# Attention output bias: added by GpSimd to the reloaded x, or by a three-row matmul

## Chip, cores, metric

One core of one Trainium2 chip runs the whole program. The metric is the device time of one execution in microseconds (us), the median of three runs. A profiled execution shows the core's engines: TensorE (PE, with its weight loads PEld), VectorE (DVE), ScalarE (ACT), GpSimd (POOL) and SyncE (SP), which issues the DMAs.

## What is computed

A small vision tower over 32 samples of 128 tokens and one class token, 1024 wide: a token stage, attention, an adapter feed-forward layer, an attention of channels, and a quantized feed-forward layer, each with a residual. The change touches the end of the first attention alone:

```python
def _L0_attn_ref(x, Wqk_w, Wqk_b, Wv_w, Wv_b, Wo_w, Wo_b):
    ...
    out = jnp.transpose(out, (0, 2, 1, 3)).reshape(b, n, H * E)
    return out @ Wo_w.T + Wo_b
...
h = h + _L0_attn_ref(_layernorm(h, axis=-1), L0_attn_Wqk_w, ..., L0_attn_Wo_w, L0_attn_Wo_b)
```

So each sample's new x is the old x, plus the projected attention output, plus a bias row of 1024 numbers that is the same for every token.

## The kernel before

The kernel is written by hand: each engine has its own program, and semaphores order them. `attend_phase` has a setup block and then a software pipeline over the 32 samples. In the pipeline every engine runs a list of stages in a fixed order; a stage's number says how many samples ahead of or behind the current step i it works. `pipeline` writes the first 8 and the last steps out and runs steps 8 to 27 in a hardware loop of two steps a turn. The lists of TensorE, VectorE and GpSimd, in the order in which each engine takes them:

```python
pipeline(pe, [(project, 0), (out_project, -2), (turn_p, -1), (mean_x, -3), (score0, 0), (values, -1),
              (score1, 0), (turn_o, -1)], 8, 28)
pipeline(pool, [(pow0, 2), (pow1, -2)], 8, 28)
pipeline(dve, [(norm_a, 2), (o_low, -2), (x_low, 1), (low_1, -3), (keep, 0), (residual, -2), (mean_out, -3),
               (stats_1, -2), (norm_o, -1), (softmax, 0)], 8, 28)
```

One sample passes through the stages like this. SP loads x (`load`); VectorE and GpSimd find its mean and its inverse deviation (`norm_a`, `pow0`); ScalarE normalizes it, VectorE splits it in two float16 parts (`x_low`, L1114), SP turns them by transposing DMAs. TensorE projects to q, k and v (`project`, L936 and L941), 72 matmuls; then scores, exponentials and values. `norm_o` (L1119 to L1128) on VectorE divides the attention output by its sum: L1123 takes the matmul result from PSUM, L1126 is a reciprocal, and L1128 multiplies two operands that both lie in SBUF, `o2` and `rs`. TensorE turns the result (`turn_o`, L991) as the last thing of a step; `project` of the next sample is queued behind it. Then the result is split in two again (`o_low`) and TensorE projects it (`out_project`, L997 to L1000) into the PSUM tile y: for each half of 512 columns three float16 matmuls of 128 rows, and a fourth, bfloat16, whose left side is a 3x128 tile of ones and whose right side is `bo3`, the scaled bias as a sum of three bfloat16 rows. `residual` on VectorE (L1087) computes y times a scale plus `x0r`, a second copy of the sample's x that SP's `reload` brings (two buffers, in the tile that the profile calls w_ffn). `stats_1` and `pow1` (VectorE L880 to L886, GpSimd L1062 to L1066) then find the mean and the inverse deviation of that new x, which ScalarE uses in `norm_1`.

In the setup block VectorE makes the three bias rows (L771, L774 to L778): a scaled copy, then twice a rounding to bfloat16 and the subtraction of what was rounded, then a last rounding. SP moves them to three partitions (L719). Behind them VectorE has L780, which waits for ScalarE's L846. `bo`, the bias spread over all 128 partitions, is loaded already in the kernel before (L715).

Of the kernel before, what the change touches and what calls it, by code (L numbers as in the profile page):

```python
# [21 lines left out]
BF16 = mybir.dt.bfloat16  # L22
I32 = mybir.dt.int32
F16 = mybir.dt.float16
ALU = mybir.AluOpType
# [3 lines left out]
P = 128  # L29
B, T, N, D = 32, 128, 64, 1024  # L30
# [43 lines left out]
def after(eng, sem, count):  # L74

    if not isinstance(count, int) or count > 0:
        eng.wait_ge(sem, count)
# [11 lines left out]
def pipeline(eng, stages, head, tail, total=B, unroll=2):  # L89

    offsets = [offset for _, offset in stages]

    def step(turn, k, static):
        for stage, offset in stages:
            if not static or 0 <= unroll * turn + k + offset < total:
                stage(unroll * turn + k + offset, turn + (k + offset) // unroll, (k + offset) % unroll)

    for i in range(-max(offsets), head):  # L100
        step(i // unroll, i % unroll, True)
    with eng.Fori(head // unroll, tail // unroll) as turn:
        for k in range(unroll):
            step(turn, k, False)
    for i in range(tail, total - min(offsets)):
        step(i // unroll, i % unroll, True)
# [541 lines left out]
def attend_phase(nc, w, ident, carried, dram):  # L648

    with ExitStack() as ctx:  # L650
        def sb(name, shape, dt=F32):
            return ctx.enter_context(nc.sbuf_tensor("at_" + name, shape, dt))

        def ps(name, shape):
            return ctx.enter_context(nc.psum_tensor("at_" + name, shape, F32))

        SC = HD ** 0.5 * HEADS ** 0.5
        bo = sb("bo", [P, D])
# [13 lines left out]
        yun, ysc, uun, cb = sb("yun", [P, 1]), sb("ysc", [P, 1]), sb("uun", [P, 1]), sb("cb", [P, 2, HEADS])  # L672
# [7 lines left out]
        xT = sb("xT", [P, KT, P])  # L680
        pair16 = xT[:].rearrange("p a b -> p (a b)").bitcast(F16).rearrange("p (k a b) -> p k a b", k=2, a=KT)
        eo, kus, kb = sb("eo", [P, 2]), sb("kus", [P, 2]), sb("kb", [P, 2])
        bo3, ones3 = sb("bo3", [3, D], BF16), sb("ones3", [3, P], BF16)
        wpair = sb("wpair", [P, 2, 2, KT, P], F16)
        wvp = sb("wvp", [P, 2, KT, P + 2 * HEADS], F16)
        wop = sb("wop", [P, 2, D], F16)
# [8 lines left out]
        y = ps("y", [P, D])  # L695

        with ExitStack() as sub:
            s = Sems(nc, sub, "ac")
            clsb = w["up"][:, 0, :]
            rest = w["up"][0:1, 1, :]  # L700
            piece = w["up"][0:1, 2:4, :].rearrange("a b d -> a (b d)").bitcast(BF16)[:, 0:3 * D]                                        .rearrange("a (k d) -> a k d", k=3)

            def tmp(name, shape):
                return sub.enter_context(nc.sbuf_tensor("at_" + name, shape, F32))
# [4 lines left out]
            with nc.Block() as block:  # L709
                @block.sync  # L710
                def _(sp):
                    sp.dma_start(clsb, dram["cls"].rearrange("a b d -> (a b d)").partition_broadcast(P)).then_inc(s["cls"], 16)
                    sp.dma_start(bqk[:], dram["bqk"].rearrange("(h c) -> h c", c=2)).then_inc(s["in"], 16)
                    sp.dma_start(bv[:].rearrange("p h e -> p (h e)"), dram["bv"].partition_broadcast(P)).then_inc(s["in"], 16)
                    sp.dma_start(bo[:], dram["bo"].partition_broadcast(P)).then_inc(s["in"], 16)  # L715
                    sp.wait_ge(s["in"], 48)
                    sp.wait_ge(s["pieces"], 1)
                    for k in range(3):
                        sp.dma_start(bo3[k:k + 1, :], piece[:, k, :]).then_inc(s["bo3"], 16)  # L719
                    sp.wait_ge(s["bo3"], 48)  # L720

                @block.gpsimd
                def _(pool):
# [12 lines left out]
                def _(dve):  # L736
# [4 lines left out]
                    dve.memset(mone[:], -1.0)  # L741
                    dve.memset(ones_row[:], 1.0)
                    dve.memset(ones[:], 1.0)
                    dve.memset(ones3[:], 1.0)
                    dve.memset(vall[:, :, HD, :], 1.0)
                    dve.memset(vcs[:], 1.0)
                    dve.memset(vc[:], 1.0).then_inc(s["ones"], 1)
# [4 lines left out]
                    go = Chain(dve, s["dve"])  # L752
# [15 lines left out]
                    go(dve.tensor_scalar(vscale[:], vscale[:], V_TOP, None, ALU.mult))  # L768
                    dve.tensor_scalar(vun[:], bound[:], 1.0 / V_TOP, None, ALU.mult)
                    go(dve.tensor_scalar(yun[:], wmb[:], bound[:], 1.0 / (V_TOP * W_TOP * SC), ALU.mult, ALU.mult))  # L770
                    go(dve.reciprocal(ysc[:], yun[:]))  # L771
                    go(dve.tensor_scalar(usv[:], unscale[:], vscale[:], None, ALU.mult))
                    dve.tensor_scalar(bvs[:], bv[:], vscale[:], None, ALU.mult)
                    go(dve.tensor_scalar(rest, bo[0:1, :], ysc[0:1, :], None, ALU.mult))  # L774
                    for k in range(2):
                        go(dve.tensor_copy(piece[:, k, :], rest))
                        go(dve.tensor_tensor(rest, rest, piece[:, k, :], ALU.subtract))
                    dve.tensor_copy(piece[:, 2, :], rest).then_inc(s["pieces"], 1)  # L778
                    dve.wait_ge(s["whi"], 1)
                    dve.scalar_tensor_tensor(wpair[:, 1], w["wqkv"][:, 0:2], wscale[:, 0:1], wpair[:, 0], ALU.mult, ALU.subtract)  # L780
                    dve.scalar_tensor_tensor(wvp[:, 1, :, 0:P], w["wqkv"][:, 2], wscale[:, 0:1], wvp[:, 0, :, 0:P],
# [66 lines left out]
        with ExitStack() as sub:  # L848
            def sb2(name, shape, dt=F32):
                return sub.enter_context(nc.sbuf_tensor("at_" + name, shape, dt))  # L850
            s = Sems(nc, sub, "at")

            x0, x0r = ([w["down"][:, 4 * n + 2 * k:4 * n + 2 * k + 2, :].rearrange("p a b -> p (a b)") for k in range(2)]
                       for n in range(2))
# [20 lines left out]
            aoTh, aoTl = sb2("aoTh", [P, P], F16), sb2("aoTl", [P, P], F16)  # L875
# [12 lines left out]
            with nc.Block() as block:  # L888
# [34 lines left out]
                def _(pe):  # L923
# [69 lines left out]
                    def out_project(b, turn, k):  # L993
                        pe.wait_ge(s["aoTl"], b + 1)
                        for half in range(2):
                            cols = slice(half * 512, half * 512 + 512)
                            pe.matmul(y[:, cols], aoTh[:], wop[:, 0, cols], start=True, stop=False)  # L997
                            pe.matmul(y[:, cols], aoTh[:], wop[:, 1, cols], start=False, stop=False)
                            pe.matmul(y[:, cols], aoTl[:], wop[:, 0, cols], start=False, stop=False)
                            last = pe.matmul(y[:, cols], ones3[:], bo3[:, cols], start=False, stop=True)  # L1000
                        last.then_inc(s["y"], 1)
                    pe.wait_ge(s["ones16"], 1)
                    pipeline(pe, [(project, 0), (out_project, -2), (turn_p, -1), (mean_x, -3), (score0, 0), (values, -1),
# [53 lines left out]
                @block.gpsimd  # L1057
                def _(pool):
                    def pow1(b, turn, k):
                        pool.wait_ge(s["l1_ve"], b + 1)  # L1060
                        after(pool, s["xl1"], b)
                        pool.tensor_tensor(rstd18[:], ve1[:], mhalf[:], ALU.pow).then_inc(s["rstd18"], 1)  # L1062
                        pool.wait_ge(s["rstd18"], b + 1)
                        pool.tensor_tensor(nb1[:], mv1[:, 0:1], rstd18[:], ALU.mult).then_inc(s["nb1p"], 1)
                        pool.wait_ge(s["nb1p"], b + 1)
                        pool.tensor_tensor(nb1[:], nb1[:], mone[:], ALU.mult).then_inc(s["nb1"], 1)  # L1066

                    def pow0(b, turn, k):
                        pool.wait_ge(s["ln_ve"], b + 1)
                        after(pool, s["xl"], b)  # L1070
                        pool.tensor_tensor(rstd8[:], ve[:], mhalf[:], ALU.pow).then_inc(s["rstd8"], 1)
                        pool.wait_ge(s["rstd8"], b + 1)
                        pool.tensor_tensor(nb0[:], mv[:, 0:1], rstd8[:], ALU.mult).then_inc(s["nb0p"], 1)
                        pool.wait_ge(s["nb0p"], b + 1)
                        pool.tensor_tensor(nb0[:], nb0[:], mone[:], ALU.mult).then_inc(s["nb0"], 1)
                    pipeline(pool, [(pow0, 2), (pow1, -2)], 8, 28)

                @block.vector
                def _(dve):
# [2 lines left out]

                    def residual(b, turn, k):
                        dve.wait_ge(s["y"], b + 1)
                        dve.wait_ge(s[f"x0r_{k}"], 16 * (turn + 1))
                        after(dve, s[f"stored{k}"], 16 * turn)
                        dve.scalar_tensor_tensor(x1[k][:], y[:], yun[:], x0r[k][:], ALU.mult, ALU.add).then_inc(s["x1"], 1)  # L1087

# [68 lines left out]
        with ExitStack() as sub:  # L1157
            def sb2(name, shape, dt=F32):
                return sub.enter_context(nc.sbuf_tensor("am_" + name, shape, dt))
            s = Sems(nc, sub, "am")  # L1160
# [816 lines left out]
def tower_program(nc, x, cls_tok, log_dt, lam, wqk, bqk, wv, bv, wo, bo, worg, down, up, keys, wq, eta,  # L1977
# [6 lines left out]
    with ExitStack() as ctx:  # L1984
# [19 lines left out]
        with ExitStack() as sub:  # L2004
            w["wqkv"] = sub.enter_context(nc.sbuf_tensor("w_wqkv", [P, 3, KT, P], F32))
            w["wq"], w["wk"], w["wv"] = (w["wqkv"][:, j] for j in range(3))
            for name, shape in (("wrouter", [P, KT, P]), ("wo", [P, D]), ("keys", [P, EXPERTS])):
                w[name] = sub.enter_context(nc.sbuf_tensor("w_" + name, shape, F32))
            weight_phase(nc, w, ident, {"wqk": wqk, "wv": wv, "wrouter": wq, "wo": wo, "keys": keys, "org": worg,
                                        "w1": w1, "w3": w3})  # L2010
            attend_phase(nc, w, ident, carried, {"cls": cls_tok, "bqk": bqk, "bv": bv, "bo": bo,
                                                 "x0": x0_dram, "x1": x1_dram, "xp": xp_dram, "down": down, "up": up})
# [25 lines left out]
```

## Time and profile before

| | us |
|---|---|
| median of 3 runs (2074.95 to 2075.63) | 2075.4 |
| the profiled execution's own time | 2072.45 |
| its span in the trace | 2070.5 |
| PE busy | 1729.3 (84%) |
| DVE busy | 1497.8 (72%) |
| ACT busy | 831.4 (40%) |
| POOL busy | 266.3 (13%) |

The attention pipeline takes the stretch from about 361 to 816 us of the span. The shares above are means over stages of very different kinds, so what matters for the change is read from rows of that stretch, below. A busy PE is not PE at its peak, as matmuls overlap; the granted clock (PEclk, 1.00 for 2.4 GHz and 0.50 for 1.2 GHz) says at which of its levels it ran.

### The profile page before, as it was taken

How to read it: one execution, taken by the hardware profiler on the slowest of the kernel's cores; microseconds unless marked ns; L12 is line 12 of the kernel's file. 1: busy time of each engine (PE TensorE's matmuls, PEld its weight loads, DVE VectorE, ACT ScalarE, POOL GpSimd, SP SyncE). 2: the span in 40 equal slices, each digit the busy share in tenths (PEclk: the TensorE clock that was granted, in tenths of full speed). 3: DMA queues.
4: the chain of work that ended last, by engine and by line, in shares of the span. 5: the costliest groups of instructions: out<-in, count | busy, mean ns of one | idle time of the engine just before them, and what ended most of it. 6: DMA issues, size and time to landing. Idle time of an engine off the chain costs nothing. (4 is left out here: it accounts for less than half of the span.)

```text
span 2070.5 us, 36299 instructions
## 1 busy us (share of the span) xinstructions
PE 1729.3 (84%) x13783; PEld 1139.1 (55%) x13844; DVE 1497.8 (72%) x3108; ACT 831.4 (40%) x1337; POOL 266.3 (13%) x294
## 2 busy tenths in 40 slices
PE   2576653799999996837999999999999999999953
PEld 1465542687877784415555555555555555556411
DVE  7998276577777775372778778787787877878754
ACT  6589271566666663030223232232322323223220
POOL 1555000122222220000000000000000000000000
PEclk7688866798888886668999999999999999999966
DMA  1134641576666663304244242432423324234110
GB/s 43 41 102 102 193 183 42 144 206 189 194 202 187 186 186 121 75 10 107 47 98 82 73 101 56 96 84 68 101 60 93 90 62 101 63 90 97 40 48 13
DMA packets 333642, 211.10 MB, mean 102 GB/s; under 512 B 282104, under 2 KB 303872, under 8 KB 333568
## 3 DMA queue, kind: packets, MB, share of 16 engines
q1 hardware_dynamic: 333264, 209.97, 39.2%
q8 instruction: 48, 0.79, 0.2%
q10 hardware_dynamic: 304, 0.13, 0.1%
q14 instruction: 26, 0.21, 0.0%
HBM read 75.50 MB, written 67.44 MB: 69 GB/s over the span
## 5 line engine op out<-in xcount | busy, mean ns | idle before, releaser
L1717 ACT ACTIVATE tw_q<-tw_yb 128x1024 bf16<-128x1024 f32 x32 | 33.8, 1057 | 430.8 <-DVE tw_yb L1504 430.8
L1729 POOL TENSOR_TENSOR tw_s<-tw_v,tw_mhalf 128x1 f32<-128x1 f32 x32 | 48.6, 1519 | 758.2 <-DVE tw_v L1515 758.2
L936 PE MATMUL at_qkv<-at_xT,at_wpair 128*128 128x128 f16 x1024 | 104.9, 284 | 26.5 <-DMA at_xT<-w_ffn 22.2
L1598 PE MATMUL tw_h<-w_w,tw_qT 128*128 128x512 bf16 x482 | 113.8, 390 | 13.1 <-DMA tw_qT<-tw_q 5.9
L1666 PE MATMUL tw_h<-w_w,tw_q2T 128*128 128x512 bf16 x481 | 114.1, 392 | 12.2 <-DMA tw_q2T<-tw_q 10.3
L1575 PE MATMUL tw_ubank<-w_ffn 128*128 128x128 f16 x512 | 90.4, 224 | 38.9 <-DMA w_ffn<-xp_scratch 36.8
L936 PEld LDWEIGHTS at_qkv<-at_xT,at_wpair 128*128 128x128 f16 x1024 | 94.6, 134 | 31.0 <-issue 27.5
L1689 ACT ACTIVATE tw_hb<-tw_hb 128x1024 f32<-128x1024 f32 x32 | 33.8, 1057 | 158.4 <-DVE tw_hb L1785 158.4
L1654 PE MATMUL tw_y<-w_ffn,tw_uTh 128*128 128x512 f16 x256 | 97.2, 380 | 0.0
L1587 PE MATMUL tw_y<-w_ffn 128*128 128x512 f16 x256 | 97.0, 379 | 0.0
L1588 PE MATMUL tw_y<-w_ffn 128*128 128x512 f16 x256 | 97.0, 379 | 0.0
L1589 PE MATMUL tw_y<-w_ffn 128*128 128x512 f16 x256 | 97.0, 379 | 0.0
L1587 PE MATMUL tw_y<-w_ffn,tw_xT 128*128 128x512 f16 x256 | 97.0, 379 | 0.0
L1588 PE MATMUL tw_y<-w_ffn,tw_xT 128*128 128x512 f16 x256 | 97.0, 379 | 0.0
L1589 PE MATMUL tw_y<-w_ffn,tw_xT 128*128 128x512 f16 x256 | 97.0, 379 | 0.0
L1656 PE MATMUL tw_y<-w_ffn,tw_uTl 128*128 128x512 f16 x256 | 97.0, 379 | 0.0
L1655 PE MATMUL tw_y<-w_ffn,tw_uTh 128*128 128x512 f16 x256 | 97.0, 379 | 0.0
L1598 PEld LDWEIGHTS tw_h<-w_w,tw_qT 128*128 128x128 bf16 x512 | 51.1, 100 | 75.8 <-DMA tw_qT<-tw_q 12.4
L1666 PEld LDWEIGHTS tw_h<-w_w,tw_q2T 128*128 128x128 bf16 x512 | 51.3, 100 | 74.7 <-DMA tw_q2T<-tw_q 10.8
L1576 PE MATMUL tw_ubank<-w_ffn 128*128 128x128 f16 x512 | 90.4, 224 | 0.0
L1577 PE MATMUL tw_ubank<-w_ffn 128*128 128x128 f16 x512 | 90.3, 224 | 0.0
L1829 DVE TENSOR_SCALAR tw_sums<-tw_rrs 1x1 f32 (+1 forms) x32 | 4.5, 141 | 118.2 <-PE tw_ubank L1636 118.2
(566 smaller groups left out, 5110.9 us busy)
## 6 DMA issues: line engine op xcount, KB each, us to landing
w_ffn<-x_scratch SPq DMA_DIRECT2D x64, 512.0 KB, 4.3
x_scratch<-tok_st SPq DMA_DIRECT2D x64, 256.0 KB, 4.2
x_scratch<-w_ffn SPq DMA_DIRECT2D x32, 512.0 KB, 3.1
xp_scratch<-w_ffn SPq DMA_DIRECT2D x32, 512.0 KB, 3.1
tw_x<-x_scratch SPq DMA_DIRECT2D x32, 512.0 KB, 4.6
out<-tw_ob SPq DMA_DIRECT2D x32, 512.0 KB, 5.0
wt_w<-in_L_ffn_w SPq DMA_DIRECT2D x16, 512.0 KB, 5.3
wt_org<-in_L_ffn_W_org SPq DMA_DIRECT2D x8, 512.0 KB, 3.7
```

Source lines behind the costliest of these rows:

```text
L936: pe.matmul(out, l, r, start=(kt == 0 and part == 0), stop=False)
L1575: pe.matmul(ubank[:, j, :], hi, xT[odd][:, kt, :], start=(kt == 0), stop=False)
L1576: pe.matmul(ubank[:, j, :], hi, xT[odd][:, KT + kt, :], start=False, stop=False)
L1577: last = pe.matmul(ubank[:, j, :], lo, xT[odd][:, kt, :], start=False, stop=(kt == KT - 1))
L1587: pe.matmul(y[:, cols], xT[odd][:, kt, :], hi, start=(kt == 0), stop=False)
L1588: pe.matmul(y[:, cols], xT[odd][:, kt, :], lo, start=False, stop=False)
L1589: pe.matmul(y[:, cols], xT[odd][:, KT + kt, :], hi, start=False, stop=False)
L1598: last = pe.matmul(h[:, cols], qT[:, kt, :], w["w1"][:, kt, cols], start=(kt == 0), stop=(kt == KT - 1))
L1654: pe.matmul(y[:, cols], uTh[:, j, :], hi, start=False, stop=False)
L1655: pe.matmul(y[:, cols], uTh[:, j, :], lo, start=False, stop=False)
L1656: last = pe.matmul(y[:, cols], uTl[:, j, :], hi, start=False, stop=(j == RT - 1))
L1666: last = pe.matmul(h[:, cols], q2T[:, kt, :], w["w3"][:, kt, cols], start=(kt == 0), stop=(kt == KT - 1))
```

## The change

The fourth matmul of each half goes, and with it `bo3`, `ones3` and all that makes them in the setup block. GpSimd gets a third stage, which adds `bo` to the reloaded x in place, and `residual` waits for that in place of the reload itself. The stage works on sample i-1 in step i, so one step ahead of `residual`.

```diff
-        bo3, ones3 = sb("bo3", [3, D], BF16), sb("ones3", [3, P], BF16)
...
-                    sp.wait_ge(s["pieces"], 1)
-                    for k in range(3):
-                        sp.dma_start(bo3[k:k + 1, :], piece[:, k, :]).then_inc(s["bo3"], 16)
-                    sp.wait_ge(s["bo3"], 48)
...
-                    dve.memset(ones3[:], 1.0)
...
-                    go(dve.reciprocal(ysc[:], yun[:]))
...
-                    go(dve.tensor_scalar(rest, bo[0:1, :], ysc[0:1, :], None, ALU.mult))
-                    for k in range(2):
-                        go(dve.tensor_copy(piece[:, k, :], rest))
-                        go(dve.tensor_tensor(rest, rest, piece[:, k, :], ALU.subtract))
-                    dve.tensor_copy(piece[:, 2, :], rest).then_inc(s["pieces"], 1)
...
-                            pe.matmul(y[:, cols], aoTl[:], wop[:, 0, cols], start=False, stop=False)
-                            last = pe.matmul(y[:, cols], ones3[:], bo3[:, cols], start=False, stop=True)
+                            last = pe.matmul(y[:, cols], aoTl[:], wop[:, 0, cols], start=False, stop=True)
...
-                    pipeline(pool, [(pow0, 2), (pow1, -2)], 8, 28)
+                    def bias(b, turn, k):
+                        pool.wait_ge(s[f"x0r_{k}"], 16 * (turn + 1))
+                        pool.tensor_tensor(x0r[k][:], x0r[k][:], bo[:], ALU.add).then_inc(s["xb"], 1)
+                    pipeline(pool, [(pow0, 2), (pow1, -2), (bias, -1)], 8, 28)
...
-                        dve.wait_ge(s[f"x0r_{k}"], 16 * (turn + 1))
+                        dve.wait_ge(s["xb"], b + 1)
```

## Rows read from the trace of the kernel before

**Rows 1.** The page's granted TensorE clock in 40 slices of the span.

```profile
PEclk7688866798888886668999999999999999999966
```

**Rows 2.** Stretches; columns: us, busy time and count per engine, PEclk, DMA share, GB/s.

```profile
430.48:442.12 11.64, 11.24 (x138) 9.21 (x138) 10.25 (x27) 8.66 (x18) 3.22 (x6) 0.99 0.71 219
442.12:455.26 13.14, 12.75 (x137) 10.57 (x137) 10.22 (x27) 9.89 (x20) 3.22 (x6) 0.88 0.84 247
591.76:605.19 13.43, 12.95 (x137) 10.82 (x137) 10.25 (x27) 9.17 (x19) 3.22 (x6) 0.87 0.67 200
605.19:619.06 13.87, 12.86 (x137) 10.71 (x137) 10.39 (x27) 8.70 (x19) 3.43 (x6) 0.88 0.63 186
...
592.08:595.49 3.41, 3.41 (x34) 3.41 (x34) 3.26 (x12) 3.38 (x11) 0.40 (x1) 0.50 0.42 151
...
605.73:609.14 3.41, 3.18 (x31) 3.18 (x32) 2.91 (x12) 3.41 (x12) 0.08 (x1) 0.50 0.28 114
```

**Rows 3.** Line L991 (turn_o): duration min/median/max, first and last start.

```profile
L991 PE MATMUL at_y<-ident,at_ao x32: 327/329/476, 390.6 to 807.9; 128*128 128x128 f32 x32
```

**Rows 4.** Waits from 420 to 800 us: total, times, longest us.

```profile
DVE w_ffn L1087 <- PE at_y L1000: 38.8, 27, 1.5
...
PE at_y L991 <- DVE at_ao L1128: 8.4, 27, 0.3
```

**Rows 5.** Timeline of one step, chosen rows: start, duration, engine, line, operation.

```profile
598.29 0.38 PE L999 MATMUL at_y<-at_wop,at_aoTl 128*128 128x512 f16 x1
...
598.61 0.38 PE L1000 MATMUL at_y<-at_bo,at_ones 3*128 3x512 bf16 x1
...
598.92 0.39 PE L997 MATMUL at_y<-at_wop,at_aoTh 128*128 128x512 f16 x1
...
599.37 0.38 PE L999 MATMUL at_y<-at_wop,at_aoTl 128*128 128x512 f16 x1
...
599.68 0.39 PE L1000 MATMUL at_y<-at_bo,at_ones 3*128 3x512 bf16 x1
...
599.99 1.09 PE L948 MATMUL at_big<-ident,w_wqkv 128*128 128x128 f32 x8
600.10 1.28 DVE L1087 SCALAR_TENSOR_TENSOR w_ffn<-at_y,at_yun,w_ffn 128x1024 f32<-128x1024 f32 x1 [1.34 <-PE at_y L1000]
...
604.41 0.19 POOL L1066 TENSOR_TENSOR at_nb<-at_nb,at_mone 128x1 f32<-128x1 f32 x1
...
604.85 0.29 DVE L1128 TENSOR_TENSOR at_ao<-at_o,at_rs 128x128 f32<-128x128 f32 x1
...
605.20 0.33 PE L991 MATMUL at_y<-ident,at_ao 128*128 128x128 f32 x1 [0.31 <-DVE at_ao L1128]
...
605.96 1.89 PE L936 MATMUL at_qkv<-at_xT,at_wpair 128*128 128x128 f16 x16 [0.44 <-issue]
```

**Rows 6.** Token stage, 128x1024 products on GpSimd, 128x2048 ones on VectorE: line summaries, timelines.

```profile
L199 POOL TENSOR_TENSOR tok_f<-tok_wswap,tok_a x8: 1904/3387/11632, 82.8 to 206.3; 128x1024 f32<-128x1024 f32 x8
...
L351 DVE TENSOR_TENSOR tok_ee<-tok_ee,tok_ph x8: 2290/2298/4006, 63.4 to 191.8; 128x2048 f32<-128x2048 f32 x8
...
204.42 1.90 POOL L199 TENSOR_TENSOR tok_f<-tok_wswap,tok_a 128x1024 f32<-128x1024 f32 x1
...
205.32 3.15 DVE L351 TENSOR_TENSOR tok_xn<-tok_xn,tok_xs 128x2048 f32<-128x2048 f32 x1 [4.50 <-ACT tok_xs L268]
```

**Rows 7.** Timeline of the same attention step a little later.

```profile
609.06 1.22 DVE L1114 TENSOR_TENSOR w_ffn<-at_xl,w_ffn 128x1024 f16<-128x1024 f32 x1
609.06 1.62 POOL L1071 TENSOR_TENSOR at_rstd<-at_ve,at_mhalf 128x1 f32<-128x1 f32 x1 [4.47 <-DVE at_ve L886]
```

**Rows 8.** Timeline of the setup block: VectorE, ScalarE.

```profile
334.68 0.73 DVE L774 TENSOR_SCALAR w_ffn<-at_bo,at_ysc 1x1024 f32<-1x1024 f32 x1
...
339.98 2.33 DVE L780 SCALAR_TENSOR_TENSOR at_wpair<-w_wqkv,at_wscale,at_wpair 128x2048 f16<-128x2048 f32 x1
...
335.89 1.13 ACT L846 ACTIVATE at_wop<-w_wo,at_wscale 128x1024 f16<-128x1024 f32 x1
```

More of the change, by code:

```diff
@@ L699, in attend_phase @@
             clsb = w["up"][:, 0, :]
-            rest = w["up"][0:1, 1, :]
-            piece = w["up"][0:1, 2:4, :].rearrange("a b d -> a (b d)").bitcast(BF16)[:, 0:3 * D]                                        .rearrange("a (k d) -> a k d", k=3)
             def tmp(name, shape):
```

## Prediction, made before the changed kernel ran

> **What bounds the kernel now.** I began with the page's clock line: in the slices of the attention pipeline TensorE is granted 7 to 9 tenths of full speed [rows 1], so the stage runs at a mix of both levels. I then cut the pipeline into steps, from one `turn_o` to the next. Over all 32 samples a step takes (807.9 - 390.6) / 31 = 13.46 us [rows 3]. TensorE is busy for nearly all of each; VectorE for 10.3 of 13.4 us [rows 2]. The waits show how the engines are tied together: VectorE waits for y ahead of `residual` (1.4 us each time), and TensorE waits for L1128 ahead of `turn_o` (0.3 us) [rows 4]. In one step read in order of time [rows 5], the ring is: `project`, `out_project`, `turn_p`, scores, values, then VectorE's L1128, `turn_o`, and the next `project` behind it in TensorE's queue. L1128 starts at 604.85, `turn_o` follows its end at once. Whatever delays L1128 delays the next sample by as much.
>
> One more thing sets the step. The step from 430.48 ran at full clock and took 11.64 us; the next has a stretch at 0.50, which is 1.2 GHz, and took 13.14 us [rows 2]. That stretch lies on the start of `project` and costs 13.14 - 11.64 = 1.5 us. In the two loop steps shown it falls there too: TensorE is busy in 3.41 and 3.18 of its 3.41 us. What preceded the fall was the thin end of a step: narrow value matmuls, scores, the wait for L1128. The two stretches start 605.73 - 592.08 = 13.65 us apart, and the two steps around them last 13.43 + 13.87 = 27.30, twice 13.65 [rows 2]: in the loop the steps and the low stretches keep pace.
>
> **What goes.** (1) Two bias matmuls per sample. From the last float16 matmul of the first half to the first of the second it is 598.92 - 598.29 = 0.63 us; two neighbours within a half are about 0.22 us apart ((599.37 - 598.92) / 2) [rows 5], so the first half gives back 0.41. After the second half, L999 at 599.37 is followed by `turn_p` at 599.99, 0.62 us; without L1000 that is between 0.22 and the 0.31 that L1000 itself shows before `turn_p`: 0.31 to 0.40 saved. Together 0.72 to 0.81 us a step, on the ring; I take 0.77. `residual` gains the same, as VectorE idles 1.34 us before it.
>
> (2) In the setup block L774 to L778 keep VectorE from 334.68 to 339.98. L780 behind them needs ScalarE's L846, which ends at 335.89 + 1.13 = 337.02 [rows 8]. So L780 moves from 339.98 to about 337.05: 2.9 us. VectorE ends this block and the pipeline starts behind it, so this counts in full; the three DMAs of SP were done beside it and count nothing.
>
> **What comes.** GpSimd adds 128x1024 floats, in each step right behind L1066. The nearest row is the same shape in the token stage: 1.90 us undisturbed [rows 6]. The new instruction waits for a reload that landed a step earlier, so it starts when L1066 ends, 604.41 + 0.19 = 604.60, or up to 0.1 later. GpSimd's own queue has room: `pow0` behind it waits 4.47 us for VectorE anyway [rows 7]. `residual` uses the sum a step later, so its new wait is never the last. No queue of SP is changed.
>
> The price is on VectorE. In the token stage a VectorE product that takes 2.29 us took 3.15 when a GpSimd product had begun before it: GpSimd ran from 204.42 to 206.32, VectorE began at 205.32, and the lengthening of 0.86 means that it got going at 206.18, shortly before GpSimd ended; the longest of that line is 4.00, a lengthening of 1.71 [rows 6]. The other way round, at 609.06 GpSimd's small power waits for VectorE's L1114 and takes 1.62 us [rows 7]. So two-operand instructions of the two engines that read SBUF exclude each other, and the first one holds. L1128 has two SBUF operands. It starts at 604.85, 0.25 us after L1066 ends. If the bias addition is first, L1128 can start at about 604.60 + 1.90 - 0.14 = 606.36 and up to 0.1 later: 1.5 to 1.6 us late, I take 1.55. That is the lower end, from an undisturbed row; the upper end by the lengthening of 1.71 is near it. The Trainium skill ("SBUF — State Buffer", Who interferes with whom) says the same with a condition that the rows here do not test by themselves: a VectorE instruction with two SBUF inputs contends with a GpSimd instruction that reads SBUF, one with a single SBUF input does not; by that `residual`, whose y is in PSUM, never blocks. The same notes ("GPSIMD Engine Reference", Elementwise side-by-side cycle accounting) give 4497 ns for an addition of 2048 floats a partition; halved, that is an estimate of 2.25 us in place of the row's 1.90, and 0.35 us more on each step where nothing else hides it.
>
> So without the clock a step changes by -0.77 + 1.55 = +0.78 us.
>
> **What the clock gives back.** TensorE would then wait 0.31 + 1.55 = 1.9 us ahead of `turn_o`. A low stretch that lies on a wait costs nothing, and on work it costs half its time: up to 0.9 us of the 1.5 can come back, more than the 0.78. Whether it does depends on where the stretch falls. The low stretches of the loop keep a distance of 13.65 us. If they keep it, a step that is longer pushes the next stretch earlier into the step, out of `project` and into the wait, until step and distance agree again. So I expect loop steps to stay at 13.65, and the steps written out, with 13.1 to 13.3 us and one of 11.64, to come up to it as well: from a mean of 13.46 to 13.65, 0.19 x 31 = +5.9 us. The bounds for a step are -0.1 (0.78 less 0.9) and +0.78, and above it if the stretches grow.
>
> Sum: +5.9 - 2.9 = +3.0 us. The profiled execution took 2072.45, 2.95 below the median of the runs; I add the difference to the median: 2075.4 + 3.0 = 2078.4, or +0.14%. By the bounds this case spans 2072 to 2085.
>
> **Rivals.** *The wait is paid in full* (the slower side). If the low stretches don't move into the wait, or a second one follows because TensorE now does less in each step, nothing of the 1.55 is given back: 31 x 0.78 = +24, less 2.9: 2096.5. For it: in the written-out steps the stretches don't keep pace with the steps, and a longer wait is itself what precedes a fall. Against it: 27.30 us for two loop steps is exactly the stretches' pace. It decides from where more than 0.1 to 0.2 us of the 0.78 stays in every step. If GpSimd also needs the 2.25 us, 31 x 0.35 = 11 more come on top.
>
> *L1128 comes first.* The margin is 0.25 us. If GpSimd takes longer than that to start the addition, or if VectorE's path is shifted by it, L1128 holds and the addition runs beside the two reductions of `softmax`, which read PSUM. The gain of 0.77 then stands: 31 x 0.77 = 24, and 2.9 from the setup: 2048.6. For it: 0.25 us is little, and the loop's register arithmetic stands before the new wait. Against it: every step shows nearly the same margin, both paths start from the same moved y, and GpSimd's instructions follow each other within 0.1 us.
>
> *The change does less than it says*: the matmuls were covered by a wait anyway. Then TensorE would idle somewhere between `out_project` and `turn_o` before y counts; the only such wait is the 0.31 us for L1128, behind the values that `out_project` delays. I give it no chance of its own; its time lies within the other cases.
>
> **How the numbers follow.** Forecast 0.55, wait paid in full 0.25, L1128 first 0.20. A measurement of this kernel can tell about 0.2%, 4.2 us, from no change, so "same" is 2071.2 to 2079.6. The forecast's own range lies mostly there: of its 0.55, 0.39 is same, 0.15 slower, 0.01 faster. The second case is slower but for 0.01, the third faster. That makes faster 0.21, same 0.40, slower 0.39. The range leaves out the third case and reaches over the second with some room: 2070 to 2101.
>
> **What would show it.** L1128 at about 1.8 us in place of 0.29, the new GpSimd row at 1.9 us right behind L1066, and about 1.9 us of waiting ahead of `turn_o` show the block. Loop steps that average 13.65 and low stretches that begin before `project` show the clock's part; 14.4 us shows that it gave nothing back. L1128 still at 0.29 and steps below 13 show the third case. L780 right behind L846 shows the setup. The forecast is wrong if a step moves by more than 0.3 us either way, or if the addition takes another time than the token stage's products.

## The result and the profile after

The changed kernel takes 2114.15 us (median of 5 runs, 2113.62 to 2116.29) against 2075.4 us (5 runs, 2073.01 to 2076.45): a ratio of 1.0193, 95% interval 1.0179 to 1.0207. It is 39 us slower; the forecast was 2078.4, and the range ended at 2101, below the 2107.5 that the prediction's own rival with the longer addition comes to (2096.5 + 11). The profiled execution took 2116.29 us, 43.8 more than the one shown before.

The attention pipeline as one stretch, after and then before (columns as in [rows 2]):

```profile
352.30:858.70 506.40, 412.67 (x4304) 368.12 (x4304) 385.83 (x832) 285.86 (x575) 174.79 (x223) 0.78 0.57 165
```

```profile
356.00:817.00 461.00, 418.12 (x4368) 346.10 (x4368) 329.00 (x832) 282.82 (x575) 100.41 (x192) 0.85 0.64 182
```

The pipeline grew by 506.4 - 461.0 = 45.4 us, which is all of the 43.8 us and 1.6 more. TensorE has 64 matmuls less; VectorE is "busy" 57 us longer with the same number of instructions; the granted clock fell from 0.85 to 0.78.

One step in order of time (chosen rows; they answer to [rows 5]; L1116, L977 and L922 are the L1128, L991 and L936 of before):

```profile
593.32 0.19 POOL L1051 TENSOR_TENSOR at_nb<-at_nb,at_mone 128x1 f32<-128x1 f32 x1
593.47 2.35 POOL L1063 TENSOR_TENSOR w_ffn<-w_ffn,at_bo 128x1024 f32<-128x1024 f32 x1
593.53 0.20 DVE L1114 RECIPROCAL at_rs<-at_o 128x8 f32<-128x8 f32 x1
593.77 2.19 DVE L1116 TENSOR_TENSOR at_ao<-at_o,at_rs 128x128 f32<-128x128 f32 x1
...
596.02 0.47 PE L977 MATMUL at_y<-ident,at_ao 128*128 128x128 f32 x1 [2.21 <-DVE at_ao L1116]
...
596.82 0.39 PE L922 MATMUL at_qkv<-at_xT,at_wpair 128*128 128x128 f16 x2 [0.33 <-issue]
```

GpSimd starts the addition 0.30 us ahead of L1116, near the 0.25 forecast, and L1116, 0.29 us of work, stands there for 2.19. The matmul of `turn_o` waits 2.21 us for it, where it waited 0.31. The same over all samples, by line (min/median/max in ns, first and last start):

```profile
L1063 POOL TENSOR_TENSOR w_ffn<-w_ffn,at_bo x32: 2338/2344/2354, 380.2 to 848.2; 128x1024 f32<-128x1024 f32 x32
```

```profile
L1116 DVE TENSOR_TENSOR at_ao<-at_o,at_rs x32: 292/2191/2202, 387.2 to 848.6; 128x128 f32<-128x128 f32 x32
```

```profile
L977 PE MATMUL at_y<-ident,at_ao x32: 472/474/477, 387.5 to 850.8; 128*128 128x128 f32 x32
```

A step takes (850.8 - 387.5) / 31 = 14.95 us, against 13.46 [rows 3]. The last row holds something more: `turn_o` takes 472 to 477 ns, in every step, where its median was 329. It now always runs at the lower clock. Two loop steps of the changed kernel, two low stretches in them (a low stretch is time at a granted clock of 0.50), and the low stretch that comes next (columns as in [rows 2]):

```profile
596.02:612.14 16.12, 13.73 (x135) 12.24 (x135) 12.27 (x27) 9.03 (x18) 5.73 (x7) 0.71 0.57 170
612.14:626.74 14.60, 12.20 (x135) 11.01 (x135) 12.17 (x27) 8.92 (x18) 5.52 (x7) 0.85 0.58 169
595.71:602.53 6.82, 6.19 (x55) 5.90 (x56) 6.02 (x14) 3.43 (x11) 2.60 (x4) 0.50 0.09 35
...
609.36:616.18 6.82, 5.01 (x45) 4.62 (x46) 6.61 (x15) 4.80 (x13) 3.13 (x5) 0.50 0.35 108
626.42:633.25 6.83, 6.21 (x55) 5.93 (x56) 6.04 (x14) 3.42 (x11) 2.61 (x4) 0.50 0.09 35
```

Each low stretch is now 6.82 us long, twice the one of [rows 2]. The one from 595.71 begins as the wait ends and covers `project` from its start; the one from 609.36 begins 2.8 us ahead of `turn_o`, at about the beginning of the wait, and still reaches 4.0 us past it. Their starts are 13.65 us and then 17.06 us apart (609.36 - 595.71, 626.42 - 609.36), where those of before kept 13.65.

In the setup, what answers to [rows 8]:

```profile
336.63 2.35 DVE L766 SCALAR_TENSOR_TENSOR at_wpair<-w_wqkv,at_wscale,at_wpair 128x2048 f16<-128x2048 f32 x1 [2.50 <-ACT at_wop L832]
```

VectorE waits 2.50 us for ScalarE there, and the line stands at 336.63 instead of 339.98: 3.35 us earlier, near the forecast of 2.9.

### The profile page after: what moved, and what is told of

It is laid out like the page before. It is cut to its first block and busy times, and to the rows that moved or that the text cites. A ratio compares the mean times of both kernels' runs of the same rounds, so it can differ in the third digit from the quotient of the medians.

```text
span 2114.6 us, 36272 instructions
## 1 busy us (share of the span) xinstructions
PE 1730.9 (82%) x13780; PEld 1163.3 (55%) x13780; DVE 1549.6 (73%) x3100; ACT 834.5 (39%) x1337; POOL 340.6 (16%) x326
## 5 line engine op out<-in xcount | busy, mean ns | idle before, releaser
L922 PE MATMUL at_qkv<-at_xT,at_wpair 128*128 128x128 f16 x1024 | 113.4, 298 | 24.9 <-DMA at_xT<-w_ffn 22.1
L1586 PE MATMUL tw_h<-w_w,tw_qT 128*128 128x512 bf16 x512 | 121.6, 393 | 12.6 <-DMA tw_qT<-tw_q 7.0
L1654 PE MATMUL tw_h<-w_w,tw_q2T 128*128 128x512 bf16 x512 | 119.9, 389 | 10.3 <-DMA tw_q2T<-tw_q 10.3
L922 PEld LDWEIGHTS at_qkv<-at_xT,at_wpair 128*128 128x128 f16 x1024 | 102.5, 141 | 29.6 <-issue 27.0
```

Source lines behind the costliest of these rows:

```text
L922: pe.matmul(out, l, r, start=(kt == 0 and part == 0), stop=False)
L1586: last = pe.matmul(h[:, cols], qT[:, kt, :], w["w1"][:, kt, cols], start=(kt == 0), stop=(kt == KT - 1))
L1654: last = pe.matmul(h[:, cols], q2T[:, kt, :], w["w3"][:, kt, cols], start=(kt == 0), stop=(kt == KT - 1))
```

## The experiments

The theory after this profile: the addition holds the read side of SBUF that L1116 needs for its second operand, TensorE's queue stands for as long, and the clock adds to it. The rivals: TensorE, with less to do, falls to the lower clock whatever GpSimd does; or the new wait and GpSimd's longer queue cost the time.

**The addition between the two power stages** (`early`).

```diff
-                    pipeline(pool, [(pow0, 2), (pow1, -2), (bias, -1)], 8, 28)
+                    pipeline(pool, [(pow0, 2), (bias, -1), (pow1, -2)], 8, 28)
```

> The addition stands between the two power stages of GpSimd instead of behind them, nothing else is changed. Theory (the addition holds the SBUF read that L1116 needs): GpSimd now adds while VectorE evicts from PSUM and normalizes, no VectorE instruction with two SBUF operands meets it, L1116 goes back to 0.29 us, and the saving of the matmuls and the setup stands: 2040 to 2052 us. Rival (the clock: TensorE has less to do in each step and so runs longer at 1.2 GHz, whatever GpSimd does): the second low stretch stays, about 2105 to 2115. Rival (the new wait of residual on the sum, or GpSimd's longer queue): 2105 or more, with the wait in front of L1075.

Measured: 2060.83 us, ratio to the kernel before 0.9941 (0.992 to 0.9963). GpSimd and VectorE in one step:

```profile
591.14 2.35 POOL L1063 TENSOR_TENSOR w_ffn<-w_ffn,at_bo 128x1024 f32<-128x1024 f32 x1
```

```profile
592.16 0.23 DVE L1084 SCALAR_TENSOR_TENSOR at_cs<-at_small,at_uun,at_cb 128x16 f32 x1 [1.03 <-PE at_small L927]
592.32 0.44 DVE L1087 SCALAR_TENSOR_TENSOR at_vall<-at_small,at_usv,at_bvs 128x128 f32 x1
593.35 1.28 DVE L1075 SCALAR_TENSOR_TENSOR w_ffn<-at_y,at_yun,w_ffn 128x1024 f32<-128x1024 f32 x1 [0.59 <-PE at_y L985]
```

The addition takes the same 2.35 us, and runs beside VectorE instructions whose tensor inputs are one in PSUM and one in SBUF, at their old durations (the third of them, L1075, only for its first 0.14 us); L1116 is back at 0.29 us. So moving one instruction in one queue is worth some 53 us, and makes the change a gain of 0.6%. The rivals of the clock and of the new wait fall as the main cause, as TensorE's work and the new wait are the same here. The gain is smaller than expected: 2060.83 lies above 2040 to 2052.

**No bias at all** (`nobias`): the third stage of GpSimd is left out, and `residual` waits for the reload.

> Leaves the output bias out altogether: no matmul, no addition, residual waits for the reload as before. Theory: 2040 to 2052 us, as the removal by itself saves 0.77 us a step and 3 us in the setup; it is the floor that a hidden addition can reach. Rival clock: about 2105 to 2115, as TensorE's work is the same as in the changed kernel.

Measured: 2050.76 us, 0.9901 (0.9868 to 0.9934), inside the expected range and 10 us below `early`. The step is (790.1 - 385.8) / 31 = 13.04 us on the mean, and 13.13 in `early`. Against before, the removal alone gives 13.46 - 13.04 = 0.42 us a step, not 0.77. A written-out step, two loop steps, a stretch in them, and another loop step:

```profile
398.20:408.95 10.75, 10.35 (x136) 9.20 (x136) 9.92 (x27) 8.15 (x18) 3.23 (x6) 1.00 0.77 187
582.40:595.90 13.50, 13.32 (x137) 12.16 (x135) 10.36 (x26) 9.33 (x20) 3.22 (x6) 0.75 0.69 204
595.90:609.89 13.99, 13.57 (x137) 12.14 (x135) 10.41 (x26) 8.79 (x19) 3.44 (x6) 0.74 0.65 187
594.26:601.08 6.82, 6.66 (x56) 6.11 (x56) 5.35 (x15) 5.58 (x13) 1.61 (x4) 0.50 0.55 172
531.25:542.21 10.96, 10.46 (x136) 9.20 (x136) 9.98 (x27) 8.44 (x18) 3.22 (x6) 1.00 0.66 203
```

At full clock a written-out step went from 11.64 to 10.75, by 0.89; that is one step of each kernel. The two loop steps take 27.49 us, as before (27.30): their low stretch is now 6.82 us long, and what the matmuls gave back went there. Most loop steps are like these two; a few run at full clock, as the last one shown; these and the written-out steps make the 0.42 on the mean. The clock as rival was not empty: it takes a part of the gain, though it does not make the loss.

**One operand of L1116 in PSUM** (`rs_in_psum`).

```diff
-            rs, rstd8 = sb2("rs", [P, HEADS]), sb2("rstd8", [P, 1])
+            rs, rstd8 = small[:, 136:144], sb2("rstd8", [P, 1])
...
```

> The changed kernel, with the reciprocal of the sums (8 columns) kept in PSUM, so that L1116 has one operand in SBUF and one in PSUM; the addition stays where it was. If two operands in SBUF are what blocks: L1116 at 0.3 us beside the addition, no wait of 2 us ahead of turn_o, 2040 to 2055 us (the addition may then meet the small two-operand instructions of softmax and shift them by about 1 us, which VectorE has idle). If any VectorE instruction that reads SBUF is blocked by GpSimd: L1116 still at 2.2 us and 2110 to 2116.

Measured: 2059.92 us, 0.9927 (0.9905 to 0.9949). The addition and, from VectorE's timeline, L1116 beside it:

```profile
601.67 2.35 POOL L1063 TENSOR_TENSOR w_ffn<-w_ffn,at_bo 128x1024 f32<-128x1024 f32 x1
```

```profile
602.33 0.29 DVE L1116 TENSOR_TENSOR at_ao<-at_o,at_small 128x128 f32<-128x128 f32 x1
```

Here L1116 starts 0.66 us into the addition and takes 0.29 us; it takes no longer in any of the 32 samples. Eight columns in another memory undo the loss, though 2059.92 again lies above the range expected (2040 to 2055). The same run has the opposite case: L1126, a maximum over eight columns that reads `cs` and `top`, both in SBUF, and takes 0.17 us by its median, starts 0.38 to 0.93 us before the addition's end in ten samples and takes 0.40 to 0.95 us there. The longest, with the addition that it waits for:

```profile
408.85 2.34 POOL L1063 TENSOR_TENSOR w_ffn<-w_ffn,at_bo 128x1024 f32<-128x1024 f32 x1
...
410.26 0.95 DVE L1126 TENSOR_TENSOR at_top<-at_cs,at_top 128x8 f32<-128x8 f32 x1
```

This is the condition of the Trainium skill ("SBUF — State Buffer", Who interferes with whom): a VectorE instruction with two SBUF inputs contends with a GpSimd instruction that reads SBUF, and one with a single SBUF input does not. The rows of before could not test it by themselves, and this run agrees: L1116 takes 0.29 us with one SBUF input, where it took 2.19 with two.

**Another operand pattern** (`bcast`).

```diff
-                        pool.tensor_tensor(x0r[k][:], x0r[k][:], bo[:], ALU.add).then_inc(s["xb"], 1)
+                        wide = x0r[k][:].rearrange("p (a c) -> p a c", a=32)
+                        pool.tensor_tensor(wide, wide, bo[:, 0:32].unsqueeze(2).to_broadcast([P, 32, 32]), ALU.add).then_inc(s["xb"], 1)
```

> The changed kernel, with the second operand of the addition read with a step of zero, 32 values each 32 times, as in the token stage's products (it adds 32 columns of the bias, so the output is another). If the operand's pattern is why the addition takes 2.35 us where the token stage's products take 1.90: 1.90 us, L1116 at 1.75, and a step 0.45 us shorter before the clock; by the prediction's step the low stretches would then go into the wait, loop steps of 13.65 and 2075 to 2085 us. If the clock gives nothing back: 14.4 us a step and 2095 to 2102. If the duration is not the pattern's: 2.35 us and 2112 to 2116.

Measured: 2089.68 us, 1.0077 (1.0057 to 1.0097), between the two ranges expected for 1.90 us. The lines of the addition and of the blocked product (L1117 in this kernel), and two steps, one written out and one of the loop:

```profile
L1064 POOL TENSOR_TENSOR w_ffn<-w_ffn,at_bo x32: 1908/1910/1912, 380.8 to 824.6; 128x1024 f32<-128x1024 f32 x32
...
L1117 DVE TENSOR_TENSOR at_ao<-at_o,at_rs x32: 292/1721/1769, 387.7 to 824.9; 128x128 f32<-128x128 f32 x32
```

```profile
415.56:429.22 13.66, 11.84 (x135) 10.74 (x135) 11.62 (x27) 8.59 (x19) 5.08 (x7) 0.87 0.76 186
571.40:585.75 14.35, 13.39 (x135) 12.08 (x135) 11.24 (x27) 8.92 (x18) 5.08 (x7) 0.74 0.57 165
```

With one operand standing still for 32 elements the addition takes the 1.90 us of the token stage's products, whose operands are broadcast too; with two full rows it takes 2.35. With 1.91 five written-out steps ahead of the loop take 13.65 to 13.66 us, the length forecast, each with one low stretch of 3.41 us. There the clock does what the prediction said. The loop steps do not hold it: the mean over all is (826.7 - 388.1) / 31 = 14.15. So even with the duration that the prediction used, the kernel would have been 0.8% slower.

**Half the bias** (`half`): `[:, 0:512]` on all three operands of the addition, so the bias of the other 512 columns is left out.

> The changed kernel, with only the first 512 columns of the bias added (the other half of it is left out), so that the addition and with it the block are about half as long. If the price is the block's length: addition about 1.2 us, L1116 about 1.1 us, that is 0.8 to 0.9 us late against 1.9. If the clock gives back a short wait, as the prediction says, steps stay at 13.4 to 13.7 and the time is 2068 to 2080; if a wait is paid in full from its first tenth, the step is that of the kernel without bias, 13.04, plus 0.85: 13.9 and about 2077 to 2082; if the loss were not the block's length, 2110 or more.

Measured: 2068.92 us, 0.9972 (0.9962 to 0.9982). The lines of the addition and of L1116, and two loop steps:

```profile
L1063 POOL TENSOR_TENSOR w_ffn<-w_ffn,at_bo x32: 1263/1266/1273, 381.4 to 805.9; 128x512 f32<-128x512 f32 x32
...
L1116 DVE TENSOR_TENSOR at_ao<-at_o,at_rs x32: 292/1111/1125, 388.2 to 806.7; 128x128 f32<-128x128 f32 x32
```

```profile
592.91:606.29 13.38, 12.07 (x135) 10.82 (x136) 11.09 (x27) 9.31 (x19) 4.44 (x7) 0.87 0.67 201
606.29:620.22 13.93, 12.09 (x136) 10.81 (x136) 11.20 (x27) 8.78 (x19) 4.65 (x7) 0.88 0.64 188
```

L1116 has a median of 1.11 us, 0.82 late, and the two loop steps take 27.31 us, as in the kernel before. At this size the clock does give the wait back in these loop steps, as the prediction had it for 1.55.

**The addition alone** (`add_alone`): the kernel before with the changed kernel's `bias` stage put in as it is, `residual` waiting for it, and the matmuls kept.

> The kernel before with the matmuls and the setup kept, and the addition put in beside them, in the changed kernel's place (so the bias is added twice). It prices the addition without the removal. If removal and addition simply add up: the changed kernel plus what the removal alone gave, 2114 + 21 = 2135, L1128 at 2.2 us in every step, step about 15.3 to 15.7. If the addition costs little where TensorE keeps its eight bias matmuls' worth of work (clock as the cause): 2080 to 2100.

Measured: 2141.83 us, 1.0323 (1.0306 to 1.0341), a step of (880.5 - 391.7) / 31 = 15.77 us. Removal and addition nearly add up: 67 us for the addition, and 27.7 less with the matmuls and their setup gone, where the removal alone gave 21. (The bias matmuls that it keeps are two a sample, not the eight that the expectation names.) But the block is not in every step at its full length; the line of the product (L1131 here), and one low stretch:

```profile
L1131 DVE TENSOR_TENSOR at_ao<-at_o,at_rs x32: 292/1805/2199, 391.4 to 879.2; 128x128 f32<-128x128 f32 x32
```

```profile
641.05:651.29 10.24, 8.84 (x71) 8.21 (x71) 8.07 (x18) 5.70 (x13) 5.73 (x7) 0.50 0.20 65
```

The product is 1.51 us late by its median, and yet a step is 15.77 - 13.46 = 2.31 us longer than before. Low stretches of 6.82 and 10.24 us come here although TensorE has all its matmuls.

**Unread matmuls in the wait** (`fill_after`): nine matmuls of 128x512 in float16, on constant weights, into a PSUM tile that is free there, ahead of `turn_o`; nothing reads their result.

> The changed kernel, with nine matmuls of 128x512 in float16 on constant weights put in ahead of turn_o, whose result nobody reads; they take about 1.9 us at full clock and lie in the wait for L1116. The block stays: L1116 at 2.2 us. If the low stretches cost the rest of the loss: they vanish or get shorter, steps of 12.8 to 13.4 and 2045 to 2065 us although TensorE does more. If the clock costs nothing, because TensorE waits anyway: 2112 to 2120.

Measured: 2088.09 us, 1.0067 (1.005 to 1.0084), a step of 14.17 us. The blocked product (L1121 here) still takes 2.2 us, and `turn_o` (L982) no longer follows it at once:

```profile
598.15 2.20 DVE L1121 TENSOR_TENSOR at_ao<-at_o,at_rs 128x128 f32<-128x128 f32 x1
...
598.93 2.92 PE L976 MATMUL at_big<-at_wpair 128*128 128x512 f16 x8
601.69 0.27 PE L982 MATMUL at_y<-ident,at_ao 128*128 128x128 f32 x1
```

More work on TensorE made the changed kernel 26 us faster. The granted clock from the first to the last `turn_o` went from 0.78 to 0.86, so at least 0.8 of the 14.95 us is the clock. The step did not fall to 13.4, as was expected at the least. One reason is in the rows: the unread matmuls, which stand ahead of `turn_o` in TensorE's queue, outlast the wait, and `turn_o` starts 1.34 us after the product's end, in place of 0.06.

**The same with the early addition** (`fill_early`, three of these matmuls; `fill6_early`, six) **and in the kernel before** (`fill_before`, three). The edit of `fill_early`, beside the earlier place of the addition:

```diff
+                    def fill(b, turn, k):
+                        for _ in range(3):
+                            pe.matmul(big[:, 0:4, :].rearrange("p a b -> p (a b)"), wpair[:, 0, 0, 0, :],
+                                      wpair[:, 0, 0, 0:4, :].rearrange("p a b -> p (a b)"), start=True, stop=True)
...
-                                  (score1, 0), (turn_o, -1)], 8, 28)
+                                  (score1, 0), (fill, -1), (turn_o, -1)], 8, 28)
```

> The kernel with the addition between the two power stages, with three such unread matmuls of 128x512 ahead of turn_o (0.65 us, of which 0.3 lie in the wait for L1116). If the low stretches are what keeps the step at 13.1 where the steps without one take 10.75 to 11: most of them vanish, 11.2 to 12 us a step and 2000 to 2030 us. If three matmuls don't change the clock: about 0.35 us a step more, 2065 to 2075.

> As the kernel with three unread matmuls and the early addition, with six (1.3 us, 1.0 of it beyond the wait for L1116). If three kept the clock up in only part of the steps, six keep it up in nearly all: steps of about 11.0 + 0.65 = 11.6 and 2005 to 2020 us. If the clock is as high as it gets with three: 0.65 us a step more, about 2045.

> The kernel before, three-row matmuls and all, with the same three unread matmuls ahead of turn_o. If the clock's part is independent of the bias: the step falls from 13.46 to about 12.0 to 12.5 (the kernel with the early addition has 12.24 and saves up to 0.8 beside), 2030 to 2050 us. If the gain of the unread matmuls comes only with the addition on GpSimd: 2070 to 2085.

Measured: `fill_early` 2026.75 us, 0.9766 (0.9748 to 0.9783), the fastest of all; `fill6_early` 2048.94, 0.988 (0.9858 to 0.9903); `fill_before` 2072.11, 0.9991 (0.9979 to 1.0002). Two loop steps of `fill_early`, then one stretch of `fill6_early`, then two loop steps of `fill_before`:

```profile
574.48:585.49 11.01, 10.83 (x140) 9.48 (x139) 10.01 (x27) 8.29 (x18) 5.53 (x7) 1.00 0.65 204
585.49:598.49 13.00, 12.39 (x140) 10.65 (x139) 10.36 (x27) 9.61 (x19) 5.73 (x7) 0.87 0.82 241
```

```profile
585.00:598.00 13.00, 12.82 (x143) 10.71 (x142) 9.89 (x26) 8.93 (x18) 5.53 (x7) 0.89 0.69 213
```

```profile
592.53:606.07 13.54, 13.36 (x142) 10.99 (x141) 10.27 (x27) 9.22 (x19) 3.23 (x6) 0.87 0.68 202
606.07:619.82 13.75, 13.40 (x142) 10.79 (x141) 10.38 (x27) 8.70 (x19) 3.44 (x6) 0.88 0.62 184
```

In most of the loop of `fill_early` every second step runs at 0.98 to 1.00 of the clock and takes 11.0 to 11.25 us; the mean step is (767.7 - 388.5) / 31 = 12.23. In `fill6_early` no loop step escapes: each is granted 0.87 to 0.91, and the mean step is 12.94. In `fill_before` every step keeps its low stretch, and two steps take 27.29 us, as without the filling. Two of the three main expectations missed: six are not better than three, and three are worth nothing in the kernel before. What decides whether a step escapes the low stretch was not settled by these runs.

## Why the prediction was wrong

**Right: the mechanism and its place.** GpSimd comes first (0.30 us ahead, 0.25 forecast), two-operand reads of SBUF exclude each other, L1116 pays, `turn_o` and the next `project` wait. `early` and `rs_in_psum` each take the conflict away in another manner and bring the time down by 53 and 54 us. L1128 coming first, the third case, did not happen. The setup gave 3.35 us where 2.9 was forecast.

**Wrong in size: the length of the addition.** The step "The nearest row is the same shape in the token stage: 1.90 us undisturbed" took the shape for the cost. That row's operands are broadcast; `bcast` shows that this is worth 2.35 - 1.91 = 0.44 us, and L1116 is 1.9 us late in place of 1.55. The estimate of 2.25 us from the Trainium skill ("GPSIMD Engine Reference", Elementwise side-by-side cycle accounting), which the sum left out, was nearer to the measured 2.35.

**Wrong: "What the clock gives back".** This is the step that decided. The forecast let a low stretch of unchanged length and distance slide into the longer wait, so that loop steps stay at 13.65 and the mean grows by 0.19. The mean grew by 14.95 - 13.46 = 1.49. In the loop of the changed kernel the low stretches are 6.82 us long instead of 3.41, and start 13.65 and 17.06 us apart by turns. What happened with a longer wait is the table: the delay is L1116's median less its 0.29 (in `half` it varies from step to step), and the steps come from the first and last `turn_o`.

| kernel | L1116 late by, us | mean step, us | step above `nobias` |
|---|---|---|---|
| `nobias` | 0 | 13.04 | 0 |
| `half` | 0.82 | 13.51 | 0.47 |
| `bcast` | 1.43 | 14.15 | 1.11 |
| changed | 1.90 | 14.95 | 1.91 |

At 0.8 us a good part is given back, at 1.4 little, and at 1.9 nothing: past the end of the wait the longer low stretches lie on `project`. This is the first rival of the prediction, the wait paid in full, whose price with the longer addition was 2107.5; it had a chance of 0.25, and the measured time is 6.7 us above it. Its reason, "because TensorE now does less in each step", is not shown as the only one: low stretches of 6.82 us come in `nobias`, with fewer matmuls and no wait, and in `add_alone`, with the wait and all matmuls. What sets their length stays open.

The reading that all but one of the steps written out take "13.1 to 13.3 us" holds for those ahead of the loop; the last four take 13.27, 14.17, 13.47 and 11.73.

**Right at full clock, but not arriving: the 0.77 us of the matmuls.** A step at full clock went from 11.64 to 10.75 without them, 0.89. Most loop steps of `nobias` stay at 27.49 us a pair, with the low stretch grown from 3.41 to 6.82 us. On the mean 0.42 us a step is left. The forecast counted the gain in full and the clock only on the side of the loss. So the change does less than it says, as the third rival had it, but through the clock and not through a wait that covered the matmuls.

Step by step this accounts for the loss: -0.42 for the matmuls and +1.91 for the block are the measured 1.49 us a step (both are differences of mean steps, so they add up by themselves), times 31 is 46.2; less 3.4 for the setup is 42.8, and the profiled execution shows 43.8.

## What to carry to other kernels

Before moving an elementwise operation to GpSimd, list which VectorE instructions will run beside it and which of them read two SBUF tensors: a short one on the critical chain pays the rest of the long one. Another place in GpSimd's queue, or one operand in PSUM, can turn such a loss into a gain. Take the duration of a GpSimd operation from a row with the same operand pattern, not only the same shape; and where the granted clock changes within a step, try a change of the step before counting on it: here the clock took part of a gain, gave back a wait of 0.8 us and did not give back one of 1.9.

## What was not expected of the hardware

- L1116's own record grows from 0.29 to 2.19 us: the wait for GpSimd stands in the profile as VectorE's busy time (386 us in place of 329), not as idle time with a releaser.
- The length of GpSimd's addition follows its columns: 1.27 us for 512 and 2.35 us for 1024, and 1.91 for 1024 with a broadcast operand.
- Three unread matmuls a step made the kernel with the early addition 34 us faster (2060.83 to 2026.75), with a granted clock of 0.90 in place of 0.80 from the first to the last `turn_o`, and changed nothing that could be told from noise in the kernel before (0.9991, 0.9979 to 1.0002).
- Two VectorE instructions of one run show the condition side by side: beside the same addition the product with one operand in PSUM keeps its 0.29 us, and the small maximum with both in SBUF goes from 0.17 to up to 0.95 us.
